# Two phases in place of three, a warm-up state by sums, PSUM in pairs, and noise added by DMAs: a state-space layer on 8 cores

## The chip, the cores and the metric

The kernel runs on the 8 NeuronCores of one Trainium2 chip as one program; the cores work on separate tokens and never exchange data. A core has TensorE (PE), VectorE (DVE), ScalarE (ACT) and GpSimd (POOL), which run their own instruction streams and wait for each other by semaphores; SyncE (SP) only issues DMAs. The metric is the device time of the slowest core in microseconds (us).

## What is computed

```python
xn = layernorm(x)                                   # x: (1, 16384, 1024)
delta = softplus(xn @ Wd.T + bd)
a_pos = softplus(a_log) + 0.0001                    # (1024, 16)
state = exp(-delta_t[:, None] * a_pos) * state + delta_t[:, None] * b_param * xn_t[:, None]   # for each token t
y_t = state.sum(-1)
real, imag = xn @ cos(theta + theta_noise), xn @ sin(phi + phi_noise)
out = x + (y @ Wo.T + bo) + sqrt(real**2 + imag**2)
```

## The kernel before, in words

The kernel runs on all 8 cores, each with 2048 tokens of its own and, ahead of them, the W = 128 tokens before (core 0: zeros). Tokens lie in NTILE = 17 tiles of P = 128; the D = 1024 features lie in 8 blocks of 128, counted by `dt`. Tile 0 is the warm-up tile: it has no output, it only brings the state to what it is where the core's tokens start.

**The scan.** For one block `dt` and one of the NST = 16 states `n`, tokens lie along the free dimension. A *step* `g` is one state of one *round*; a round is one entry of `ROUNDS` (phase, block, first and last column), 16 steps each. At step `g` ACT computes abar = exp(nega * delta) (L857) into one of NAB = 4 slots of `abar`, DVE runs the recurrence state = abar * state + vm over the columns (L879, `tensor_tensor_scan`) into one of NGR = 8 slots of `grot`, and LAG = 5 steps later PE multiplies that slot by a diagonal matrix of the parameter b (`bdg`, made on POOL, L220) and adds the 16 states up in PSUM (`emit_diag`, L786). After state 15 ACT copies the sum to `ybf` (L800). The input vm = delta * xn is put into PSUM by one DVE instruction for each block and phase (`emit_vm`, L422), into one of two buffers. The last state of a round is kept in `gcar` for the next phase by `carry` on ACT, four states at a time (L890).

Tokens are scanned in three phases of 768, 768 and 640 columns (`PTILES`, `PSTART`, `PLEN`), the 128 warm-up tokens among them in the first; one phase after the other goes through all 8 blocks: 24 units `u` = 8 * phase + `dt`. The first unit and the last are cut in two rounds, so that the scan can start early and end late: 26 rounds, 416 steps.

**The rest is hung on the steps.** The loop over `g` at L812 writes each engine's order by hand: `at(step, ...)` and `on_dve(step, ...)` run something at a step; `on_act` puts ACT work in a queue of which up to three pieces go behind each step's exponential; `on_pe` puts groups of matmuls in a queue that is served by a credit of columns (L817). This work is:

- `job_ln`, `emit_stats`, `emit_norm`: layer norm of a tile (statistics on DVE L237 to L240, the division on POOL L254), transposes on PE (L266), a copy to `xt` on ACT and from there a store to DRAM (`xnt`, read back as `x32` for vm) and a cast to `xnbf` on POOL (L467). The first six tiles are done before and during the first rounds (`startup_tile`, `startup_evac`).
- `job_wd`: xn times Wd in PSUM (L288), softplus by Exp and Ln on ACT (L301, L308).
- `job_trig`: two blocks of theta or phi and of their noise are loaded by SP, added on POOL (L493), and go through Sin on ACT (L503) into `cos_bf`, `sin_bf`. Sin needs another table than Exp: a table load before and one after. There are 8 such jobs.
- `job_ffn`: real and imaginary part of one tile (L549), each half squared on ACT (L565), added on POOL, root by Ln and Exp on ACT, x added on POOL (L584), the result stored to DRAM (`resd`).
- `job_out`: y times Wo of one tile in two halves (L616, L624), copied by ACT (L641), `resd` added on POOL (L649), stored to `out`. The last two tiles are added by DVE instead (`evac_tail`, L663).

PSUM has eight banks of 512 columns: three for the two vm buffers, two for y, and three single banks that all other matmuls take in turn (`next_bank`).

The step itself, which the argument needs most:

```python
            if g >= NAB:
                wait("scalar", "V", scan_v[g - NAB])
...
                wait("vector", "T", diag_t[g - NGR])
...
            wait("vector", "S", exp_s[g])
            wait("vector", "V", vm_ok[u])
```

## Time and profile before

| what | us |
|---|---|
| median of 3 runs (lowest, highest) | 744.34 (744.31, 745.23) |
| the profiled execution, its own time | 744.95 |
| its span on the slowest core (core 1), first to last instruction | 743.4 |
| spans of the 8 cores | 738.4 to 743.4 |
| busy in that span: DVE, ACT, PE, POOL | 683.6, 547.2, 470.6, 292.8 |

The trace is of one execution; its rows are read on core 1. Its own time is 1.55 above its span (what lies ahead of the first and behind the last instruction) and 0.6 above the median. "Busy" is the time in which at least one instruction of a group ran; since an engine's next instruction may begin before the one before has ended, busy time over count is somewhat less than the mean duration.

### The profile page before, as it was taken

How to read it: one execution, taken by the hardware profiler on the slowest of the kernel's cores; microseconds unless marked ns; L12 is line 12 of the kernel's file. 1: busy time of each engine (PE TensorE's matmuls, PEld its weight loads, DVE VectorE, ACT ScalarE, POOL GpSimd, SP SyncE). 2: the span in 40 equal slices, each digit the busy share in tenths (PEclk: the TensorE clock that was granted, in tenths of full speed). 3: DMA queues.
4: the chain of work that ended last, by engine and by line, in shares of the span. 5: the costliest groups of instructions: out<-in, count | busy, mean ns of one | idle time of the engine just before them, and what ended most of it. 6: DMA issues, size and time to landing. Idle time of an engine off the chain costs nothing.

```text
span 743.4 us, 8685 instructions; the slowest of 8 cores (738.4 to 743.4 us)
## 1 busy us (share of the span) xinstructions
PE 470.6 (63%) x2120; PEld 211.5 (28%) x2120; DVE 683.6 (92%) x512; ACT 547.2 (74%) x838; POOL 292.8 (39%) x138
## 2 busy tenths in 40 slices
PE   2555553544535656976866876767778687764592
PEld 1312220211202322432423333333334333331140
DVE  4559999999999999999999999999999999999931
ACT  3458977868878777777779787886787778877730
POOL 1751553454254872244544345231333333332030
PEclk9996665766656898889999999888889999995596
DMA  8398419854251103234143152310322313232023
GB/s 236 113 206 247 122 70 218 222 169 119 77 158 47 59 4 104 78 132 161 40 135 123 69 164 79 103 46 29 104 85 103 131 60 107 75 104 105 2 111 116
DMA packets 40081, 82.43 MB, mean 111 GB/s; under 512 B 2656, under 2 KB 20192, under 8 KB 40032
## 3 DMA queue, kind: packets, MB, share of 16 engines
q1 hardware_dynamic: 37984, 77.94, 32.4%
q0 software_dynamic: 2048, 3.93, 3.7%
q8 instruction: 19, 0.31, 0.2%
q14 instruction: 30, 0.25, 0.1%
HBM read 60.10 MB, written 25.69 MB: 115 GB/s over the span
## 4 chain that ended last, share of the span: by engine, by line
DVE 34%; PE 22%; ACT 19%; issue 19%; DMA 3%; POOL 2%; DVEq 1%; ACTq 0%; POOLq 0%; SPq 0%
DVE grot L879 30%; ACT abar L857 10%; PE ps L549 6%; PE ps L786 6%; PE ps L288 5%; PE ps L624 5%; ACT spe L301 2%; DVE ps L422 1%; ACT ybf L800 1%; DMA wk<-resd 1%; DVE bn L237 1%; DVE bn L238 1%; DMA xs<-xin 1%; DMA out<-wk 1%; ACT wk L565 1%
## 5 line engine op out<-in xcount | busy, mean ns | idle before, releaser
L879 DVE TENSOR_TENSOR_SCAN grot<-abar,gcar,ps 128x768 bf16<-128x768 f32 (+3 forms) x416 | 629.3, 1588 | 21.6 <-ACT abar L857 18.9
L857 ACT ACTIVATE abar<-delta,nega 128x768 f32<-128x768 f32 (+3 forms) x416 | 347.8, 850 | 119.4 <-DVE grot L879 116.9
L786 PE MATMUL ps<-grot,bdg 128*128 128x256 bf16 (+3 forms) x800 | 193.6, 348 | 230.6 <-DVE grot L879 163.9
L786 PEld LDWEIGHTS ps<-grot,bdg 128*128 128x128 bf16 x800 | 67.2, 102 | 350.5 <-issue 323.4
L288 PE MATMUL ps<-xnbf,wd_bf 128*128 128x384 bf16 (+1 forms) x384 | 85.2, 383 | 5.4 <-DVE xnbf L342 3.0
L254 POOL TENSOR_SCALAR xs<-xs,mv,rstd 128x1024 f32<-128x1024 f32 x11 | 44.3, 4027 | 81.4 <-DVE grot L879 73.0
L549 PE MATMUL ps<-cos_bf,xnbf 128*128 128x512 bf16 x256 | 70.0, 423 | 0.5 <-ACT wk L641 0.5
L584 POOL TENSOR_TENSOR wk<-wk 128x1024 f32<-128x1024 f32 x16 | 38.5, 2404 | 79.8 <-ACT wk L580 79.8
L549 PE MATMUL ps<-sin_bf,xnbf 128*128 128x512 bf16 x256 | 67.6, 412 | 0.0
L571 POOL TENSOR_TENSOR wk<-wk 128x1024 f32<-128x1024 f32 x16 | 38.3, 2394 | 74.2 <-ACT wk L565 74.2
L624 PE MATMUL ps<-wo_bf,ybf 128*128 128x512 bf16 x256 | 65.1, 400 | 0.0
L220 POOL TENSOR_SCALAR_AFFINE_SELECT bdg<-csts 128x2048 bf16<-128x2048 f32 x24 | 48.2, 2006 | 36.7 <-PE ps L786 33.4
L649 POOL TENSOR_TENSOR wk<-wk 128x1024 f32<-128x1024 f32 x14 | 33.0, 2355 | 67.2 <-ACT wk L641 67.2
L288 PEld LDWEIGHTS ps<-xnbf,wd_bf 128*128 128x128 bf16 x384 | 43.6, 115 | 41.6 <-issue 27.8
L493 POOL TENSOR_TENSOR wk<-wk 128x1024 f32<-128x1024 f32 x16 | 37.3, 2351 | 11.4 <-DMA wk<-thn 11.4
L565 ACT ACTIVATE wk<-ps 128x512 f32<-128x512 f32 x64 | 37.2, 582 | 4.6 <-PE ps L549 4.5
L549 PEld LDWEIGHTS ps<-cos_bf,xnbf 128*128 128x128 bf16 x256 | 26.5, 106 | 33.2 <-issue 11.1
L549 PEld LDWEIGHTS ps<-sin_bf,xnbf 128*128 128x128 bf16 x256 | 26.5, 105 | 32.2 <-issue 9.7
L624 PEld LDWEIGHTS ps<-wo_bf,ybf 128*128 128x128 bf16 x256 | 26.3, 103 | 30.2 <-issue 6.0
L301 ACT ACTIVATE spe<-ps,csts 128x384 f32<-128x384 f32 (+1 forms) x48 | 26.5, 552 | 10.8 <-PE ps L288 9.8
L467 POOL CAST xnbf<-xt 128x1024 bf16<-128x1024 f32 x11 | 11.4, 1037 | 51.4 <-ACT xt L460 34.7
L308 ACT ACTIVATE delta<-spe 128x384 f32<-128x384 f32 (+1 forms) x48 | 24.3, 507 | 4.4
(61 smaller groups left out, 314.0 us busy)
## 6 DMA issues: line engine op xcount, KB each, us to landing
wk<-xin SPq DMA_DIRECT2D x20, 512.0 KB, 6.3
resd<-wk SPq DMA_DIRECT2D x16, 512.0 KB, 3.0
wk<-resd SPq DMA_DIRECT2D x16, 512.0 KB, 4.9
out<-wk SPq DMA_DIRECT2D x14, 512.0 KB, 3.0
xs<-xin SPq DMA_DIRECT2D x13, 512.0 KB, 7.6
xnt<-xt SPq DMA_DIRECT2D x13, 512.0 KB, 3.8
x<-xnt SPq DMA_DIRECT2D x15, 384.0 KB, 7.4
wk<-tht SPq DMA_DIRECT2D x8, 512.0 KB, 9.2
```

The lines of the kernel that those rows point to most:

```text
L220: bdg_ok[u] = ("G", pool(lambda e: e.affine_select(out=dst, in_=src, pattern=[[0, NST], [-1, P]], base=0, channel_multiplier=1, compare_op ...
L254: fn = (lambda e: e.tensor_scalar(out=src, in0=src, scalar1=mv[:, 2 * i:2 * i + 1], scalar2=rstd[:, i:i + 1], op0=ALU.subtract, op1=ALU.mult))
L288: t = run("tensor", lambda e, k=k: e.matmul(ps[:, BANK[b]:BANK[b] + c1 - c0], wd_bf[:, dt * D + k * P:dt * D + (k + 1) * P], xnbf[:, k * T ...
L301: s1 = act(lambda e: e.activation(out=spe[:, c0:c1], in_=ps[:, BANK[b]:BANK[b] + c1 - c0], func=AF.Exp, bias=bdc_s[:, dt:dt + 1]))
L549: t = run("tensor", lambda e, k=k: e.matmul(ps[:, BANK[b]:BANK[b] + 512], xnbf[:, k * TTOT + j * P:k * TTOT + (j + 1) * P], mat[:, k * D + ...
L565: s_ = act(lambda e: e.activation(out=dst[:, h * 512:(h + 1) * 512], in_=ps[:, BANK[b]:BANK[b] + 512], func=AF.Square))
L571: g = pool(lambda e: e.tensor_tensor(out=r2, in0=r2, in1=i2, op=ALU.add))
L584: g2 = pool(lambda e: e.tensor_tensor(out=r2, in0=r2, in1=wks(sl), op=ALU.add))
L624: t = run("tensor", lambda e, k=k, sl=sl: e.matmul(ps[:, BANK[b]:BANK[b] + 512], ybf[:, sl * TP + c:sl * TP + c + P], wo_bf[:, k * D + h * ...
L786: diag_t[g] = run("tensor", lambda e, x0=x0, x1=x1: e.matmul(ps[:, Y0 + x0:Y0 + x1], bdg[:, (par * NST + n) * P:(par * NST + n + 1) * P], ...
L857: exp_s[g] = act(lambda e, a=a, ln=ln, par=par, c0=c0, c1=c1, dt=dt, n=n: e.activation(out=abar[:, a:a + ln], in_=delta[:, par * TP + c0:p ...
L879: scan_v[g] = dve(lambda e, gs=gs, a=a, ln=ln, par=par, c0=c0, c1=c1, dt=dt, n=n: e.tensor_tensor_scan(out=grot[:, gs:gs + ln], data0=abar ...
```

## The change

It does eleven things.

1. **Two phases.** After the 128 warm-up tokens come two phases of 1024 columns. `ROUNDS` has 20 entries: the first unit's columns 0 to 1152 in three rounds of 256, 384 and 512, then fourteen rounds of 1024, and the last unit in 512, 384 and 128. 320 steps.
2. **Warm-up state by sums** (`job_warm`). For blocks 1 to 7 the scan starts at column 128. The state there is the sum over the warm-up tokens of vm times exp(nega * (sum of the later deltas)): a short product with Wd and softplus, a reversed running sum by a DVE scan of 127 columns, a POOL product over 16 x 128 elements, one ACT exponential of 2048 elements, a second POOL product and a tree of POOL additions of 1024, 512, ... 16 elements.
3. **Fewer, wider buffers.** NAB 4 to 3, NGR 8 to 6, LAG 5 to 3, with slots of 1024 columns. One vm buffer in place of two: `emit_vm` now comes just ahead of the unit's first scan and waits for the last scan of the unit before.
4. **PSUM in pairs.** The work other than the scan takes two pairs of banks (`take_pair`, `pair_job`) in place of three single ones, and ACT empties a pair of 1024 columns by one instruction.
5. **Noise by DMAs** (`job_trig`). Theta or phi is loaded by SP; the noise is added onto it by an accumulating DMA that POOL issues. The 16 blocks are done in three batches of 5, 5 and 6, with one pair of table loads each; a batch's sines wait for its DMAs on ACT.
6. **Startup.** Tile 0 is loaded first. Two tiles (before: three) are done before the first scan, with casts by DVE straight from PSUM; tiles 2 to 8 follow at fixed steps, two of their divisions on ACT.
7. **The end.** For tiles 9 to 15 the first five blocks of y times Wo are multiplied early and added to `resd` in SBUF (`job_acc`); at the end only blocks 5 to 7 remain (`job_fin`). Tile 16 is done whole at the end. The last two tiles are added by DVE (`emit_fin_dve`).
8. Layer norm of tiles 9 to 16, all FFN work and the output of tiles 1 to 8 get other steps; FFN starts once the sines are done.
9. The ACT queue gets a credit, by cost and step, in place of three pieces a step; the PE credit is 1.35 columns for each ns of a step.
10. The carry is taken two states at a time, in 32 bits.
11. The startup's tiles lie in buffers that `wo_bf`, `cos_bf` and `sin_bf` take later.

The diff, cut to what the prediction speaks of:

```diff
-TP = 768
-PTILES = ((0, 6), (6, 12), (12, 17))
-PSTART = (0, 768, 1536)
-PLEN = (768, 768, 640)
-NGR = 8
-NAB = 4
+TP = 1024
+PB = (128, 1152)
+PTILES = ((1, 9), (9, 17))
+NGR = 6
+NAB = 3
 NYB = 12
-LAG = 5
+LAG = 3
...
-ROUNDS = ([(0, 0, 0, 384), (0, 0, 384, 768)]
-          + [(0, dt, 0, 768) for dt in range(1, 8)]
-          + [(1, dt, 0, 768) for dt in range(8)]
-          + [(2, dt, 0, 640) for dt in range(7)]
-          + [(2, 7, 0, 384), (2, 7, 384, 640)])
...
+ROUNDS = ([(0, 0, 0, 256), (0, 0, 256, 640), (0, 0, 640, 1152)]
+          + [(0, dt, 128, 1152) for dt in range(1, 8)]
+          + [(1, dt, 1152, 2176) for dt in range(7)]
+          + [(1, 7, 1152, 1664), (1, 7, 1664, 2048), (1, 7, 2048, 2176)])
...
+        def take_pair():
+            i = min((i for i in range(2) if pair_free[i] is not None), key=lambda i: pair_last[i])
+            wait_all("tensor", pair_free[i])
+            pair_free[i] = None
+            pair_n[0] += 1
+            pair_last[i] = pair_n[0]
             return i
...
+        load_x(0)
         l_cst = load("LI", csts[:], cst)
...
+        load_x(1)
...
+        for i in range(2, 9):
+            load_x(i)
...
+        def st_wd(t0, t1):
+            b = take_pair()
+            t = emit_wd(0, b, 0, t0, t1)
+            delta_ok[0] = emit_softplus(0, delta[:, t0:t1], b, t1 - t0, t, [])
...
+        for i in (0, 1):
+            st_stats(i)
+        for i in (0, 1):
+            st_norm(i, "vector")
...
+        for i in (0, 1):
+            v = st_cast_dve(i, tr[i][0], tr[i][1])
+            st_copy(i, tr[i][0], [("V", v)])
+        st_wd(0, 256)
...
+        st_stats(2)
+        st_norm(2, "vector")
+        st_stats(3)
...
+        st_norm(3, "scalar")
+        st_vm(0, 256)
+        v_r0 = [vm_ok[0]]
+        st_finish(2)
...
+        def pair_job(step, cols, parts, done, rank=2):
+            st = {}
+            def go(n):
+                if n == 0:
+                    st["b"] = take_pair()
+                st["t"] = parts[n](st["b"])
+                if n + 1 < len(parts):
+                    on_pe(now[0], cols, lambda: go(n + 1), 0)
+                else:
+                    done(st["b"], st["t"])
+            on_pe(step, cols, lambda: go(0), rank, True)
+        l32 = {}
...
         def emit_vm(u):
             p, par = u // 8, u % 2
             wait("vector", "S", delta_ok[u])
             wait("vector", f"L32{par}", l32[u])
-            if u >= 2:
-                wait("vector", "V", unit_scan_v[u - 2])
-            n = PLEN[p]
+            wait("vector", "V", unit_scan_v[u - 1])
+            sl = dslot(u, PB[p], PB[p] + TP)
             vm_ok[u] = dve(lambda e: e.tensor_tensor(
-                out=ps[:, par * TP:par * TP + n], in0=delta[:, par * TP:par * TP + n],
-                in1=x32[:, par * TP:par * TP + n], op=ALU.mult))
+                out=ps[:, 0:TP], in0=delta[:, sl], in1=x32[:, sl], op=ALU.mult))
...
+        def job_warm(u, step):
+            dt = u % 8
+            st = {}
+            wait("sync", xnt_ok[0][0], xnt_ok[0][1])
+            wait_all("sync", wm_last["x"])
+            st["x"] = load("LXW", wmx[:], xnt[dt, :, 0:P])
+            def done(b, t):
+                def sp():
+                    st["d"] = emit_softplus(dt, wmd[:], b, P, t, wm_last["d"])
+                    on_dve(now[0] + 2, later)
+                on_act(now[0] + 1, 650, sp)
+            def later():
+                wait("vector", "S", st["d"])
+                wait_all("vector", wm_last["s"])
+                v = dve(lambda e: e.tensor_tensor_scan(
+                    out=wms[:, P - 2::-1], data0=one1[:, 0:P - 1], data1=wmd[:, P - 1:0:-1],
+                    initial=0.0, op0=ALU.mult, op1=ALU.add))
+                wait("gpsimd", "V", v)
+                wait("gpsimd", "S", st["d"])
+                wait("gpsimd", "LXW", st["x"])
+                wait("gpsimd", "G", g_na)
+                wait("gpsimd", "G", warm_g.get(u - 1))
+                na = nega[:, dt * NST:(dt + 1) * NST].unsqueeze(2).to_broadcast([P, NST, P])
+                g = pool(lambda e: e.tensor_tensor(
+                    out=E3, in0=na, in1=wms[:].unsqueeze(1).to_broadcast([P, NST, P]),
+                    op=ALU.mult))
+                gx = pool(lambda e: e.tensor_tensor(out=wmx[:], in0=wmx[:], in1=wmd[:],
+                                                    op=ALU.mult))
+                wm_last["s"] = [("G", g)]
+                wm_last["d"] = [("G", gx)]
+                on_act(now[0] + 3, 1950, lambda: expo(g, gx))
+            def expo(g, gx):
+                wait("scalar", "G", g)
+                s = act(lambda e: e.activation(out=E, in_=E, func=AF.Exp))
+                at(now[0] + 3, lambda: reduce(s, gx))
+            def reduce(s, gx):
+                wait("gpsimd", "S", s)
+                wait("gpsimd", "G", gx)
+                g = pool(lambda e: e.tensor_tensor(
+                    out=E3, in0=E3, in1=wmx[:].unsqueeze(1).to_broadcast([P, NST, P]),
+                    op=ALU.mult))
+                wm_last["x"] = [("G", g)]
+                n = P // 2
+                while n >= 1:
+                    wait("gpsimd", "G", g)
+                    dst = E3[:, :, 0:n] if n > 1 else gcar[:, dt * NST:(dt + 1) * NST].unsqueeze(2)
+                    g = pool(lambda e, n=n, dst=dst: e.tensor_tensor(
+                        out=dst, in0=E3[:, :, 0:n], in1=E3[:, :, n:2 * n], op=ALU.add))
+                    n //= 2
+                warm_g[u] = g
+            pair_job(step, 1024, [lambda b: emit_wd(u, b, 0, 0, P)], done, 1)
...
+        def job_trig(batches, gap):
+            jobs = batches[0]
             toks = []
-            for (a, b_, dst, k, ub), (sa, sb) in pairs:
...
-                la = load(f"LW{sa}", wks(sa), a[k * P:(k + 1) * P, :])
-                lb = load(f"LW{sb}", wks(sb), b_[k * P:(k + 1) * P, :])
...
-            def add():
-                gs = []
-                for ((a, b_, dst, k, ub), (sa, sb)), (la, lb) in zip(pairs, toks):
-                    wait("gpsimd", f"LW{sa}", la)
...
-                    g = pool(lambda e, sa=sa, sb=sb: e.tensor_tensor(
-                        out=wks(sa), in0=wks(sa), in1=wks(sb), op=ALU.add))
...
-            def sines(gs):
-                for ((a, b_, dst, k, ub), (sa, sb)), g in zip(pairs, gs):
-                    wait("scalar", "G", g)
+            for m, (a, b_, dst, k, ub) in enumerate(jobs):
+                wait_all("sync", wk_free[m])
+                toks.append(load(f"LW{m}", wks(m), a[k * P:(k + 1) * P, :]))
+            def add(m):
+                a, b_, dst, k, ub = jobs[m]
+                wait("gpsimd", f"LW{m}", toks[m])
+                sem = f"LN{k if ub else 8 + k}"
+                toks[m] = (sem, run("gpsimd", lambda e: e.dma_start(
+                    out=wks(m), in_=b_[k * P:(k + 1) * P, :], accum_op=ALU.add), sem, 16))
+                if m == len(jobs) - 1:
+                    on_act(now[0] + 3, 2600 + 1100 * len(jobs), sines)
+            def sines():
+                for m, (a, b_, dst, k, ub) in enumerate(jobs):
+                    wait("scalar", toks[m][0], toks[m][1])
                     wait("scalar", "V", v_c)
-                    s_ = act(lambda e, dst=dst, k=k, ub=ub, sa=sa: e.activation(
-                        out=dst[:, k * D:(k + 1) * D], in_=wks(sa), func=AF.Sin,
+                    wait_all("scalar", xt_done)
+                    s_ = act(lambda e, dst=dst, k=k, ub=ub, m=m: e.activation(
+                        out=dst[:, k * D:(k + 1) * D], in_=wks(m), func=AF.Sin,
                         bias=(epsc[:, 1:2] if ub else 0.0), scale=1.0))
-                    wk_free[sa] = [("S", s_)]
+                    wk_free[m] = [("S", s_)]
                     trig_s[0] = s_
-            def adds():
-                gs = add()
-                on_act(now[0] + 4, lambda: sines(gs))
-            at(step, adds)
+                if len(batches) > 1:
+                    at(now[0] + gap, lambda: job_trig(batches[1:], gap))
+                else:
+                    trig_end()
+            for m in range(len(jobs)):
+                at(now[0] + 5 + m, lambda m=m: add(m))
...
+            pair_job(step, 3072, [lambda b, h=h: emit_wo(j, b, h, range(NEAR), True, True)
+                                  for h in range(2)], done)
...
+            def evac(b, t):
+                o, s_e = evac_o(b, t)
+                put_out(o, s_e, j, ASL[j], acc[j][0], acc[j][1])
+            pair_job(step, 1536, [lambda b, h=h: emit_wo(j, b, h, range(NEAR, 8), False, True)
+                                  for h in range(2)], done)
...
+        def emit_fin_dve(j, b, h, t):
...
+            v = dve(lambda e: e.tensor_tensor(
+                out=sl, in0=ps[:, PAIR[b] + h * 512:PAIR[b] + (h + 1) * 512], in1=sl,
+                op=ALU.add))
...
+        at(0, lambda: st_stats(4))
+        at(1, lambda: st_norm(4, "gpsimd"))
+        at(2, lambda: st_finish(3))
+        at(3, lambda: st_stats(5))
+        at(4, lambda: st_norm(5, "gpsimd"))
+        at(6, lambda: st_finish(4))
+        at(7, lambda: st_stats(6))
+        at(8, lambda: st_wd(256, 640))
+        at(9, lambda: st_norm(6, "scalar"))
+        at(11, lambda: st_stats(7))
+        at(12, lambda: st_norm(7, "gpsimd"))
+        at(12, lambda: st_finish(5))
+        at(15, lambda: st_stats(8))
+        on_dve(16, lambda: st_vm(256, 640))
+        at(17, lambda: st_finish(6))
+        at(18, lambda: st_norm(8, "scalar"))
+        at(20, lambda: st_finish(7))
+        at(22, lambda: st_finish(8))
+        at(25, lambda: st_wd(640, 1152))
...
+        for u in range(1, 16):
+            f = first[u - 1] if u > 1 else 33
+            at(f + 1, lambda u=u: emit_load32(u))
+            at(f, lambda u=u, f=f: job_wd(u, f))
+            at(f + 6, lambda u=u: emit_bdg(u))
+            on_dve(first[u], lambda u=u: emit_vm(u))
+        for dt in range(1, 8):
+            s = first[dt] - 26 if dt > 1 else 23
+            at(s, lambda dt=dt, s=s: job_warm(dt, s))
...
+        cuts = (0, 5, 10, 16)
+        at(34, lambda: job_trig([trig_jobs[a:b] for a, b in zip(cuts, cuts[1:])], 1))
...
+        def trig_end():
+            emit_bo3()
+            s0 = now[0] + 2
+            for n, j in enumerate(range(1, 17)):
+                s = s0 + ((243 - s0) * n) // 16
+                at(s, lambda j=j, s=s: job_ffn(j, s))
...
+        for n, i in enumerate(range(9, 17)):
+            s = 42 + 11 * n
+            at(s, lambda i=i, s=s: job_ln(i, s + 5, "gpsimd"))
+        for n, j in enumerate(range(1, 9)):
+            s = 166 + 9 * n
+            at(s, lambda j=j, s=s: job_out(j, s))
+        for n, j in enumerate(range(9, 17)):
+            at(254 + n, lambda j=j: job_acc_load(j))
+            if j < 16:
+                at(256 + 3 * n, lambda j=j, s=256 + 3 * n: job_acc(j, s))
+        for n, j in enumerate(range(9, 13)):
+            s = 288 + LAG + 1 + 3 * n
+            at(s, lambda j=j, s=s: job_fin(j, s))
+        for n, j in enumerate(range(13, 15)):
+            s = 304 + LAG + 1 + 2 * n
+            at(s, lambda j=j, s=s: job_fin(j, s))
...
+            yev = emit_diag(g - LAG) if g >= LAG else None
+            credit = min(credit + 1.35 * step_ns(g), 5000.0)
```

## Rows read from the trace of the kernel before

**Rows 1.** The page: busy us of each engine, share of the span, instructions.

```profile
PE 470.6 (63%) x2120; PEld 211.5 (28%) x2120; DVE 683.6 (92%) x512; ACT 547.2 (74%) x838; POOL 292.8 (39%) x138
```

**Rows 2.** Groups by line and shape (busy us, mean ns | idle before).

```profile
L879 DVE TENSOR_TENSOR_SCAN grot<-abar,gcar,ps 128x768 bf16<-128x768 f32 x240 | 412.3, 1792 | 2.8 <-ACT abar L857 1.7 <-ACT gcar L890 1.1
L857 ACT ACTIVATE abar<-delta,nega 128x768 f32<-128x768 f32 x240 | 221.1, 932 | 81.1 <-DVE grot L879 80.8
L879 DVE TENSOR_TENSOR_SCAN grot<-abar,gcar,ps 128x640 bf16<-128x640 f32 x112 | 162.2, 1528 | 0.8 <-ACT abar L857 0.8
...
L879 DVE TENSOR_TENSOR_SCAN grot<-abar,gcar,ps 128x384 bf16<-128x384 f32 x48 | 44.4, 997 | 14.6 <-ACT abar L857 13.1 <-ACT gcar L890 1.4
...
L879 DVE TENSOR_TENSOR_SCAN grot<-abar,gcar,ps 128x256 bf16<-128x256 f32 x16 | 10.7, 737 | 3.4 <-ACT abar L857 3.4
...
L857 ACT ACTIVATE abar<-delta,nega 128x256 f32<-128x256 f32 x16 | 7.8, 505 | 1.7 <-DVE grot L879 1.4
```

**Rows 3.** Timeline of DVE, 0 to 75 us (start, duration; in brackets idle before, releaser).

```profile
8.24 0.68 DVE L238 BATCH_NORM_STATS2 bn<-xs 128x6 f32<-128x512 f32 x1
9.02 0.21 DVE L240 BATCH_NORM_AGGREGATE mv<-bn 128x2 f32<-128x12 f32 x1
...
29.78 1.92 DVE L879 TENSOR_TENSOR_SCAN grot<-abar,gcar,ps 128x384 bf16<-128x384 f32 x2 [1.81 <-ACT abar L857]
...
44.68 9.16 DVE L879 TENSOR_TENSOR_SCAN grot<-abar,gcar,ps 128x384 bf16<-128x384 f32 x10 [7.72 <-ACT abar L857]
```

**Rows 4.** Timeline of all engines, 712 to 744 us: the end.

```profile
716.14 0.75 DVE L879 TENSOR_TENSOR_SCAN grot<-abar,gcar,ps 128x256 bf16<-128x256 f32 x1 [0.20 <-ACT abar L857]
...
717.50 1.89 PE L624 MATMUL ps<-wo_bf,ybf 128*128 128x512 bf16 x8
...
728.38 3.47 PE L624 MATMUL ps<-wo_bf,ybf 128*128 128x512 bf16 x8
```

**Rows 5.** All instructions of line 422 (duration ns min/median/max).

```profile
L422 DVE TENSOR_TENSOR ps<-delta,x x23: 806/942/2535, 70.4 to 681.8; 128x768 f32<-128x768 f32 x15, 128x640 f32<-128x640 f32 x8
```

**Rows 6.** Groups by line, all shapes: vm on DVE, and POOL's longest.

```profile
L254 POOL TENSOR_SCALAR xs<-xs,mv,rstd 128x1024 f32<-128x1024 f32 x11 | 44.3, 4027 | 81.4 <-DVE grot L879 73.0 <-ACT rstd L248 8.4
...
L493 POOL TENSOR_TENSOR wk<-wk 128x1024 f32<-128x1024 f32 x16 | 37.3, 2351 | 11.4 <-DMA wk<-thn 11.4
...
L422 DVE TENSOR_TENSOR ps<-delta,x 128x768 f32<-128x768 f32 (+1 forms) x23 | 25.4, 1105 | 0.0
```

**Rows 7.** Timeline, 274 to 280 us: a vm beside POOL.

```profile
275.49 2.35 POOL L584 TENSOR_TENSOR wk<-wk 128x1024 f32<-128x1024 f32 x1 [2.51 <-ACT wk L580]
276.13 2.54 DVE L422 TENSOR_TENSOR ps<-delta,x 128x768 f32<-128x768 f32 x1
```

**Rows 8.** Timeline of all engines, 0 to 46 us: what the start waits for.

```profile
27.88 7.54 POOL L254 TENSOR_SCALAR wk<-wk,mv,rstd 128x1024 f32<-128x1024 f32 x2 [2.82 <-ACT lnv L245]
...
39.85 2.72 PE L288 MATMUL ps<-xnbf,wd_bf 128*128 128x384 bf16 x8 [2.34 <-POOL xnbf L342]
```

**Rows 9.** Timeline, 138 to 160 us: one of the eight sine jobs.

```profile
138.07 1.28 ACT L503 ACT_TABLE_LOAD   x1
139.37 2.19 ACT L503 ACTIVATE cos_bf<-wk,epsc 128x1024 bf16<-128x1024 f32 x2
...
142.87 0.94 ACT L857 ACTIVATE abar<-delta,nega 128x768 f32<-128x768 f32 x1
...
143.91 10.34 DVE L879 TENSOR_TENSOR_SCAN grot<-abar,gcar,ps 128x768 bf16<-128x768 f32 x6 [1.67 <-ACT abar L857]
```

**Rows 10.** DMA issues: KB each, median us from issue to landing.

```profile
wo_bf<-wot POOLq DMA_DIRECT2D x1, 2048.0 KB, 31.5
wd_bf<-wdl POOLq DMA_DIRECT2D x7, 256.0 KB, 11.6
out<-wk SPq DMA_DIRECT2D x4, 256.0 KB, 2.2
```

**Rows 11.** Busy time by stretch (PE, weight loads, DVE, ACT, POOL, granted clock, DMA).

```profile
560.00:620.00 60.00, 47.04 (x242) 21.99 (x240) 60.00 (x43) 46.99 (x69) 20.59 (x10) 0.94 0.29 105
```

835 lines of the change are left out of this document (431 added, 404 removed).

## The prediction

> **What bounds the kernel now.** I read the page first, then the groups by line and shape, then the timelines of the start, of a sine job and of the end. The page shows DVE busy for 683.6 of 743.4 us, 92%, ahead of ACT with 74% [rows 1]. The groups say with what: 416 scans take 629.3 of it (the 240 of 768 columns 412.3, the 112 of 640 columns 162.2), and before scans of 768 and 640 columns DVE idles 2.8 and 0.8 us in total [rows 2]. So from about 75 to 710 us the time is DVE's work, and ACT, PE and POOL count only where they make a scan wait. The rest lies at the two ends. At the start the first scan begins at 29.78 us, and gaps of up to 7.72 us follow while tiles 3 to 5 arrive [rows 3]. At the end the last scan is over at 716.9 us and the span at 743.4, so 26.5 us of it hold two tiles of output [rows 4].
>
> Measurements of this kernel tell a difference of about 0.2% from none. The sum below is made against the profiled span of 743.4; the execution's own time is 1.55 more, 744.95, which is 0.6 above the median of 744.34.
>
> **Scans: -40.3 us.** Busy time over count is 1.718 us at 768 columns, 1.448 at 640, 0.925 at 384, 0.669 at 256 [rows 2]. The slope is 2.11 ns a column between the upper two and 2.04 between 384 and 640, so 1024 columns give 2.24 to 2.26; I take 2.25, and 1.19 for 512, 0.41 for 128 (0.669 less 128 columns). After: 224 x 2.25 + 32 x 1.19 + 32 x 0.925 + 16 x 0.669 + 16 x 0.41 = 589.0, against 629.3. Some 29 us of this are the 14,336 columns of warm-up that seven blocks no longer scan, 11 are the fixed part of 96 fewer scans. Bounds: 3 either way.
>
> **vm: 0.** It has a median of 0.942 and a minimum of 0.806 us at 768 and 640 columns [rows 5], which gives 1.20 at 1024: 15 x 1.20 and 9 pieces of about 0.3 are 20.7, against 27.0 (25.4 [rows 6] and six pieces), or -6.3. But mean and median of the 23 differ by 0.16 us, in all 4 us, and one of them shows why: started 0.64 us after a POOL addition, it took 2.54 us and ended 0.83 after POOL did [rows 7]. It has two operands in SBUF, as the warm-up scan has, and the change gives POOL products of 2048 elements in phase 0: at 2.351 us for 1024 elements [rows 6] they last 4.7. Of the 22 such DVE instructions I expect 6 us of this, bounds 2 and 14.
>
> **Waits of DVE on itself: +5.1.** With one vm buffer, vm waits for the last scan before it and the next scan for vm, 15 times two. Back to back a DVE instruction starts some 0.07 us before the one before has ended; behind a wait on DVE's own semaphore it started 0.10 after it (8.92 to 9.02 [rows 3]). That is 0.17 x 30. No reason excludes it; the lower bound is half.
>
> **Warm-up scans: +2.9**, 7 x 0.41. Their POOL chain is 4.7 + 4.7 + 5.5 us for the tree, 15 us a unit. A unit takes DVE some 39 us, and POOL's other work in it (1.5 divisions at 4.0 us [rows 6] with their casts, one `bdg`, DMA issues) I estimate at 11, so it is hidden from the second block on; if POOL were full, each unit's first scan would wait for it. The 16 additions of 2.35 us [rows 6] that leave POOL were hidden under scans too and give nothing, nor do the 16 noise loads that leave SP's queue; POOL now issues them, and in the first batch some stand behind a warm-up product.
>
> **First scan: -4, and +1.5 for one more tile's statistics behind it.** Tile 0's load is issued first, but DVE, PE and ACT still do the same chain for two tiles; the second wait on ACT, the third tile's cast and a 384-wide product become a 256-wide one, and two more tiles' statistics stand ahead of the scan. Stepping through it with the durations of the start I come to 25.8 us. Bounds 23 and 30.
>
> **Startup rounds: +2.3.** Before, the 48 scans of 384 columns idle 14.6 us [rows 2], 1.81 of it ahead of the very first [rows 3], so 12.8 behind it. After, the first round is 16 x 0.67 us, and `st_wd(256, 640)` at step 8 stands in ACT's and PE's order ahead of the next exponentials. It needs tiles 2 to 4, and POOL must divide tiles 4 and 5 in turn first (7.54 us for two, then casts; the product of 8 x 384 columns took 2.72 [rows 8]). I count 8 us of DVE idle there, 3 at `st_wd(640, 1152)`, and 4 at the first warm-up, where ACT's exponential waits for a 4.7 us POOL product with only three scans of 0.93 us ahead. 15 in all, bounds 8 and 24.
>
> **Sines: +12.8.** This is the dearest part. ACT is in order: behind a batch stand the exponentials, softplus and the copies of y, and DVE waits for the exponentials. The job of 2 sines took ACT from 138.07 to 142.87, and with four slots DVE idled 1.67 us [rows 9]; other jobs cost next to nothing. After, three slots cover 3 x 2.25 = 6.75 us, of which two exponentials of 1.14 us (1.138 by the line through 0.921 at 768 and 0.488 at 256 columns [rows 2]) must come off. A batch of five cosines is 2 x 1.30 + 5 x 1.1 = 8.1 us and costs 1.14 + 8.1 + 1.14 - 6.75 = 3.6; the batch of six 4.7; the first falls at step 46 among scans of 1.19 us, where it costs 0.70 + 8.1 + 0.70 - 3.57 = 5.9. With 0.3 for a late DMA that is 14.5, against 1.7 before. That 10 of 16 table loads go saves ACT 13 us, off the path. The Trainium skill, "ScalarE: Activation LUTs", section "What ACT_TABLE_LOAD costs", gives a switch about 2.66 us, a load of 1283 ns and a drain of 1380 ns. The rows agree with the load, but the sine starts 1.30 us after the load did, so no drain shows between them; by the page the six switches would cost about 8 us more.
>
> How long an accumulating DMA takes no row shows. The nearest are POOL's own: 11.6 us for 256 KB written, and 31.5 for 2 MB [rows 10]. The last of a batch may take about 12 us (three steps of 2.25, a table load and four sines) before ACT waits longer than counted, so by the first row it just fits. By the second, taken whole, each batch waits 19 us more. I take the first, since its size is nearer (512 KB), and keep both. The Trainium skill, "DMA: Bandwidth & Descriptors", "Anatomy of one DMA — SWDGE (gpsimd) path", has 2 us and the bytes over 436 GB/s, 3.2 us for 512 KB, at which nothing would wait and the last rival below falls away; the rows are several times that, in a loaded stretch.
>
> **The end: -16, and +1.6 in the last rounds.** The last scan is followed by its diagonal product and the copy of y, 0.8 us; tile 15's rest, 6 products at 0.236 (8 took 1.89 [rows 4]), 1.4; tile 16 whole, 18 products, 4.2; the DVE addition, 0.7; the store, 2.2 [rows 10] and its issue 0.4: about 10 in place of 26.5. If TensorE falls to its lower clock, as where 8 products took 3.47 [rows 4], it is 15. I take 10.5. The two loads and two stores in series that fill the old end are gone, because `resd` is already in SBUF. In the last two rounds ACT has six copies of 1024 columns (a sine of that size takes 1.1 [rows 9]) to fit between short exponentials: 5 us lost against the 3.4 of the 256-wide scans [rows 2].
>
> **Lag between ACT and PE: +4.** `LAG` 3 and work queued on ACT one step after its product (before: two) leave ACT waiting for PE more often. I take 4, bounds 0 and 20.
>
> **Sum:** -40.3 - 0.3 + 5.1 + 2.9 - 4 + 1.5 + 2.3 + 12.8 - 16 + 1.6 + 4 = -30.4, so a span of 713.0 and a time of 714.5 us, 4.0% less than the median.
>
> **Rivals.**
>
> *The shallower buffers cost little: 695.* The sines hide behind statistics and vm on DVE (as most jobs do now), the start packs as written, ACT's lag is nothing: 11 + 4.5 + 4 off the sum. For it: 352 wide scans with 3.6 us of idle time under the same kind of schedule [rows 2]. Against it: three slots are 6.75 us of cover only when ACT is fully ahead.
>
> *ACT waits for PE throughout: 734.* The lag costs 20 in place of 4, with FFN and output at their densest (steps 175 to 243). Against it: there PE must do some 4200 columns in 2.36 us, 1780 a us; from 560 to 620 us it now does 640 + 320 + 1092 + 838 columns per 1.52 us, 1900 a us, with DVE busy for all 60 us [rows 11].
>
> *The warm-up sums come late: 739.* If POOL takes twice as long over broadcast operands, 30 us and the other 11 exceed a unit's 39 us, and seven units wait about 3.5 us each, 25 in all. The change then gives back what it saved in columns. POOL's affine_select with a broadcast source and its additions speak for the normal rate.
>
> *ACT stands empty at each switch of tables for as long again as the load: 722.* Six times 1.28 us of the load [rows 9] are 7.7 more. Against it: the sine follows the load at once.
>
> *The accumulating DMAs hold ACT: 771, slower.* Each batch waits 19 us more by the 2 MB row. It decides from 22 us between the last issue and its landing: 10 us beyond the 12 that are covered, three times, eat the 30.
>
> **Chances.** Forecast 0.58, little cost 0.20, ACT behind PE 0.07, late sums 0.06, empty switches 0.02, late DMAs 0.07. Faster by over 0.2%: all but the last, less 0.02 for late sums that eat the whole gain: 0.91; within 0.2%: 0.02; slower: 0.07. The forecast's own range is 702 to 727. The range for 8 in 10 takes in most of the first rival and the second: 692 to 738.
>
> **What would show it.** Right: 320 scans with some 589 us of busy time; first scan near 26 us, the last near 704, about 10 us behind it; three gaps of 4 to 6 us on DVE, each behind a batch of sines; a gap of some 4 us and one of some 3 in the first two rounds; vm with 0.1 us ahead and behind it. Wrong: POOL's product of 2048 elements far from 4.7 us, an accumulating DMA that lands 20 us after its issue, DVE idle on ACT in the steady stretch by more than 10 us, or a scan of 1024 columns away from 2.25 us.

## The result, and the profile after

The changed kernel takes 759.55 us (median; 758.40 to 761.55), the kernel before beside it 744.79. The ratio is 1.0198, with a 95% interval of 1.0169 to 1.0226: **slower by 2.0%**, where 714.5 and a range of 692 to 738 were forecast. The profiled execution took 758.74, with a span of 757.2 on core 3, against 743.4 before. The forecast span was 713.0, so 44 us are to be found.

The page's first part, of the kernel after (as [rows 1]):

```profile
span 757.2 us, 7272 instructions; the slowest of 8 cores (751.5 to 757.2 us)
PE 472.0 (62%) x1800; PEld 187.0 (25%) x1800; DVE 652.1 (86%) x420; ACT 511.6 (68%) x658; POOL 358.7 (47%) x209
```

DVE's work fell by 31.5 us, and the span grew by 13.8: DVE now idles 105 us where it idled 60. The groups of DVE by line and shape, of the kernel after (as [rows 2]; busy us, mean ns | idle before and what ended it):

```profile
L1110 DVE TENSOR_TENSOR_SCAN grot<-abar,gcar,ps 128x1024 bf16<-128x1024 f32 x224 | 504.7, 2325 | 40.6 <-ACT gcar L1122 32.6 <-ACT abar L1080 6.2 <-DVE ps L494 0.9
L1110 DVE TENSOR_TENSOR_SCAN grot<-abar,gcar,ps 128x512 bf16<-128x512 f32 x32 | 38.1, 1258 | 11.7 <-ACT abar L1080 11.5
L1110 DVE TENSOR_TENSOR_SCAN grot<-abar,gcar,ps 128x384 bf16<-128x384 f32 x32 | 30.1, 994 | 12.0 <-ACT gcar L1122 9.3 <-ACT abar L1080 2.6
L494 DVE TENSOR_TENSOR ps<-delta,x 128x1024 f32<-128x1024 f32 x15 | 18.7, 1246 | 1.6
L1110 DVE TENSOR_TENSOR_SCAN grot<-abar,gcar,ps 128x256 bf16<-128x256 f32 x16 | 11.5, 740 | 14.5 <-ACT abar L1080 7.5 <-ACT gcar L1122 7.0
L1110 DVE TENSOR_TENSOR_SCAN grot<-abar,gcar,ps 128x128 bf16<-128x128 f32 x16 | 6.3, 459 | 4.7 <-ACT abar L1080 4.7
L533 DVE TENSOR_TENSOR_SCAN wms<-one,wmd 128x127 f32<-128x127 f32 x7 | 5.9, 842 | 0.0
L407 DVE TENSOR_TENSOR ps<-delta,sin_f 128x128 f32<-128x128 f32 x4 | 5.2, 1364 | 0.0
```

The wide scans cost what was forecast (504.7 / 224 = 2.253 us, against 2.25), but 40.6 us of idle time stand before them. Half of that is one gap. The timeline of DVE after, 184 to 236 us (start, duration, in brackets the idle time before):

```profile
184.96 1.78 DVE L533 TENSOR_TENSOR_SCAN wms<-one,wmd 128x127 f32<-128x127 f32 x1
186.66 2.32 DVE L1110 TENSOR_TENSOR_SCAN grot<-abar,gcar,ps 128x1024 bf16<-128x1024 f32 x1
196.76 13.54 DVE L1110 TENSOR_TENSOR_SCAN grot<-abar,gcar,ps 128x1024 bf16<-128x1024 f32 x6 [7.79 <-ACT gcar L1122]
210.41 1.23 DVE L494 TENSOR_TENSOR ps<-delta,x 128x1024 f32<-128x1024 f32 x1
...
233.57 4.59 DVE L1110 TENSOR_TENSOR_SCAN grot<-abar,gcar,ps 128x1024 bf16<-128x1024 f32 x2 [20.43 <-ACT gcar L1122]
```

The gap is put down to ACT, so ACT's timeline is read next, same stretch:

```profile
193.15 1.06 ACT L648 ACTIVATE sin_f<-wk 128x1024 bf16<-128x1024 f32 x1 [2.38 <-DMA wk<-phn]
...
203.68 1.15 ACT L1080 ACTIVATE abar<-delta,nega 128x1024 f32<-128x1024 f32 x1 [1.00 <-DVE grot L1110]
230.45 1.91 ACT L553 ACTIVATE wk<-wk 128x2048 f32<-128x2048 f32 x1 [25.62 <-POOL wk L542]
232.26 1.13 ACT L1080 ACTIVATE abar<-delta,nega 128x1024 f32<-128x1024 f32 x1
```

ACT stood 25.6 us at unit 4's warm-up exponential, and with it all exponentials queued behind. It waited for POOL's warm-up product (L542), whose input, the warm-up scan, was over at 186.74. What POOL did instead, its timeline in the same stretch:

```profile
200.91 1.03 POOL L902 CAST bo<-wk 128x1024 bf16<-128x1024 f32 x1 [10.68 <-DMA wk<-bo]
...
210.62 3.73 POOL L898 TENSOR_SCALAR wk<-wk,csts 128x1024 f32<-128x1024 f32 x1 [0.18 <-POOL wk L907]
...
225.75 1.04 POOL L913 CAST bo<-wk 128x1024 bf16<-128x1024 f32 x1
226.75 3.60 POOL L542 TENSOR_TENSOR wk<-nega,wms 128x2048 f32<-128x2048 f32 x1
```

This is `emit_bo3`, which splits the output bias into three bf16 rows. The change calls it at the end of the sines. Its load takes slots 3 to 5 and so waits for the last sine (194.2); POOL, in order, stands 10.7 us at it, then runs its 12 operations until 226.8, and only then the product that ACT, and so DVE, waits for.

The end came as forecast. The last scans and the last two additions on DVE after (as [rows 4]):

```profile
743.17 3.08 DVE L1110 TENSOR_TENSOR_SCAN grot<-abar,gcar,ps 128x128 bf16<-128x128 f32 x8 [1.13 <-ACT abar L1080]
...
752.24 0.69 DVE L874 TENSOR_TENSOR wk<-ps,wk 128x512 f32<-128x512 f32 x1 [2.21 <-PE ps L764]
754.12 0.69 DVE L874 TENSOR_TENSOR wk<-ps,wk 128x512 f32<-128x512 f32 x1 [1.18 <-PE ps L764]
```

From the last scan's end (746.25) to the span's end it is 10.95 us, where it was 26.5.

### The profile page after: what moved, and what is told of

The parts are those of the page before. It is cut to its first block, busy times and chain, and to the rows that moved or that the text cites. A ratio compares the mean times of both kernels' runs of the same rounds, so it can differ in the third digit from the quotient of the medians.

```text
span 757.2 us, 7272 instructions; the slowest of 8 cores (751.5 to 757.2 us)
## 1 busy us (share of the span) xinstructions
PE 472.0 (62%) x1800; PEld 187.0 (25%) x1800; DVE 652.1 (86%) x420; ACT 511.6 (68%) x658; POOL 358.7 (47%) x209
## 4 chain that ended last, share of the span: by engine, by line
DVE 30%; issue 20%; ACT 15%; PE 14%; POOL 12%; DMA 7%; DVEq 0%; ACTq 0%; SPq 0%; POOLq 0%
DVE grot L1110 27%; ACT abar L1080 8%; PE ps L327 4%; DMA wk<-xin 3%; PE ps L764 3%; PE ps L1029 3%; PE ps L696 3%; POOL wk L567 2%; POOL wk L559 2%; ACT wk L712 2%; POOL wk L542 1%; DMA wk<-thn 1%; POOL wk L898 1%; DMA wk<-phn 1%; ACT delta L338 1%
## 5 line engine op out<-in xcount | busy, mean ns | idle before, releaser
L1110 DVE TENSOR_TENSOR_SCAN grot<-abar,gcar,ps 128x1024 bf16<-128x1024 f32 (+4 forms) x320 | 590.6, 1912 | 83.4 <-ACT gcar L1122 48.9
L1080 ACT ACTIVATE abar<-delta,nega 128x1024 f32<-128x1024 f32 (+4 forms) x320 | 308.0, 977 | 104.6 <-DVE grot L1110 102.7
L1029 PE MATMUL ps<-grot,bdg 128*128 128x512 bf16 (+2 forms) x544 | 192.1, 433 | 226.0 <-DVE grot L1110 205.0
L327 PE MATMUL ps<-xnbf,wd_bf 128*128 128x512 bf16 (+3 forms) x320 | 80.6, 410 | 32.0 <-ACT xt L609 25.3
L717 POOL TENSOR_TENSOR wk<-wk 128x1024 f32<-128x1024 f32 x16 | 37.7, 2354 | 97.4 <-ACT wk L712 97.4
L696 PE MATMUL ps<-cos_f,xnbf 128*128 128x512 bf16 x256 | 74.1, 448 | 2.0 <-ACT sin_f L648 2.0
L764 PE MATMUL ps<-wo_f,ybf_f 128*128 128x512 bf16 x256 | 67.7, 407 | 0.0
L730 POOL TENSOR_TENSOR wk<-wk 128x1024 f32<-128x1024 f32 x16 | 37.7, 2356 | 59.9 <-ACT wk L726 47.5
L696 PE MATMUL ps<-sin_f,xnbf 128*128 128x512 bf16 x256 | 60.2, 380 | 0.1
L712 ACT ACTIVATE wk<-ps 128x1024 f32<-128x1024 f32 x32 | 32.4, 1012 | 19.5 <-PE ps L696 19.1
L567 POOL TENSOR_TENSOR wk<-wk 128x1024 f32<-128x1024 f32 (+5 forms) x42 | 38.3, 912 | 6.4 <-POOL wk L567 0.5
L790 POOL TENSOR_TENSOR wk<-wk 128x1024 f32<-128x1024 f32 x12 | 28.2, 2354 | 19.0 <-ACT wk L780 19.0
L542 POOL TENSOR_TENSOR wk<-nega,wms 128x2048 f32<-128x2048 f32 x7 | 25.2, 3607 | 15.8 <-DVE wms L533 15.8
L696 PEld LDWEIGHTS ps<-sin_f,xnbf 128*128 128x128 bf16 x256 | 24.9, 98 | 31.4 <-issue 2.1
L780 ACT ACTIVATE wk<-ps 128x1024 f32<-128x1024 f32 x21 | 21.3, 1015 | 8.6 <-PE ps L764 4.1
```

The source lines that it names most:

```text
L327: t = run("tensor", lambda e, k=k: e.matmul(ps[:, PAIR[b] + c:PAIR[b] + c + t1 - t0], wd_bf[:, dt * D + k * P:dt * D + (k + 1) * P], xnbf[ ...
L567: g = pool(lambda e, n=n, dst=dst: e.tensor_tensor(out=dst, in0=E3[:, :, 0:n], in1=E3[:, :, n:2 * n], op=ALU.add))
L696: t = run("tensor", lambda e, k=k: e.matmul(ps[:, PAIR[b] + h * 512:PAIR[b] + (h + 1) * 512], xnbf[:, k * TTOT + j * P:k * TTOT + (j + 1) ...
L712: s_ = act(lambda e: e.activation(out=dst, in_=ps[:, PAIR[b]:PAIR[b] + D], func=AF.Square))
L717: g = pool(lambda e: e.tensor_tensor(out=r2, in0=r2, in1=i2, op=ALU.add))
L730: g2 = pool(lambda e: e.tensor_tensor(out=r2, in0=r2, in1=wks(sl), op=ALU.add))
```

## The experiments

Theory after the result: the bias chain in POOL's order is worth some 20 us, the sines and the start are dearer than counted, and the rest of the sum holds. Rivals: POOL is simply too full in phase 0; the accumulating DMAs are the price; wider steps are worse by themselves. Times are medians, beside 744.9 to 745.9 for the kernel before.

**1. The bias chain left out**

```diff
         def trig_end():
-            emit_bo3()
...
+        bo3_z = pool(lambda e: e.memset(bo3[:], 0.0))
```

> The changed kernel without the chain that splits the output bias into three bf16 rows: no load of the bias, none of its 12 POOL operations; bo3 is zeroed once at the start (the bias that is passed is zero). Theory: these 12 operations and the load stand in POOL's order ahead of unit 4's warm-up product from 190 to 227 us, ACT's warm-up exponential waits 25.6 us for that product, every exponential behind it too, and DVE idles 20.4 us. Then the time falls by 17 to 21, to 739 to 743, POOL starts that product within 3 us of its scan's end, and no gap of DVE over 5 us is left after the sines. Rival: POOL is simply too full in phase 0 and the warm-up sums come late whatever stands ahead of them. Then the time falls by less than 8, to 752 or more, and the gap moves to a later unit's warm-up exponential.

740.61 us, ratio 0.9929 (0.9903 to 0.9955): 18.9 less than 759.55. Unit 4's product now starts right behind the division that precedes it, and ACT's exponential (L554 here) does not wait. POOL in this kernel, from 186 us, then ACT, 204 to 207 us:

```profile
186.74 4.95 POOL L299 TENSOR_SCALAR xs<-xs,mv,rstd 128x1024 f32<-128x1024 f32 x1
190.50 4.76 POOL L543 TENSOR_TENSOR wk<-nega,wms 128x2048 f32<-128x2048 f32 x1
```
```profile
204.16 1.15 ACT L1080 ACTIVATE abar<-delta,nega 128x1024 f32<-128x1024 f32 x1 [0.99 <-DVE grot L1110]
205.21 1.89 ACT L554 ACTIVATE wk<-wk 128x2048 f32<-128x2048 f32 x1
```

The theory holds and the rival (752 or more) falls. No gap over 3.1 us is left behind the sines, but vm grew from 18.7 to 24.9 us in all (run 9 comes to this).

**2. The bias chain kept, but late**

```diff
-            emit_bo3()
...
+        at(140, lambda: emit_bo3())     # in xs and slots 6, 7; one POOL operation every second step
```

> The whole computation; the bias chain stays, but is issued from step 140 on, one POOL operation in every second step, when the last warm-up sum is done, in xs and slots 6 and 7 in place of slots 3 to 5. Theory (its place in POOL's order costs, not its work): as the run without the chain, 739 to 743. Rival (28 us of work more on POOL cost wherever they lie): 745 to 755.

742.16, ratio 0.9959 (0.9944 to 0.9974). The place in POOL's order was the cost; the work itself shows as some 1.5 us (742.16 against 740.61). With this alone the change is faster than the kernel before, by 0.4%, but still above the forecast range.

**3. No warm-up sums**

```diff
-            at(s, lambda dt=dt, s=s: job_warm(dt, s))
```

> The changed kernel without the seven warm-up chains (blocks 1 to 7 of phase 0 start from a zero state; this leaves out part of the computation); the bias chain stays where the change put it. Theory: nobody now waits for what stands behind the chain in POOL's order, so the 20.4 us go as without the chain, and with them the two waits of 2.9 and 2.0 us for a warm-up product at the start, 4 us of vm pieces that were held beside POOL, and seven warm-up scans (2.9 us): 33 us less, 723 to 731. Rival (the bias chain also holds the bdg, the divisions or the noise behind it, so its price stays): 737 to 745.

718.67, ratio 0.9645 (0.9602 to 0.9688): 40.9 less, more than the 33 that were expected. Against run 1 the warm-up sums cost 21.9. The groups and gaps of the two traces say where: warm-up scans 5.4 us, the four vm pieces of columns 640 to 1152 4.3 (5.2 to 0.9), vm 5.0, a division of layer norm on DVE 1.6 (2.4 to 0.8), DVE's idle time 7.9 (80.0 to 72.1). The gaps behind the sines alone shrink by 7.6 (19.1 to 11.5): POOL issues the noise DMAs behind its own sums (rows under run 9). Of the bias chain's gap 3.9 us are left here, in which ACT waits for an FFN addition that now stands behind the chain.

**4. No noise**

```diff
-                sem = f"LN{k if ub else 8 + k}"
-                toks[m] = (sem, run("gpsimd", lambda e: e.dma_start(
-                    out=wks(m), in_=b_[k * P:(k + 1) * P, :], accum_op=ALU.add), sem, 16))
+                toks[m] = (f"LW{m}", toks[m])
```

> As the run without the bias chain, and the 16 accumulating DMAs of the noise are left out too (the angles are theta and phi alone); batches, steps and table switches stay. It divides the 20.5 us that DVE idles beside the three batches of sines into waits for the DMAs and the length of a batch. Theory: ACT's 10 us of waits inside the batches (3.7, 1.6 and 5.1) are the DMAs', and what remains is the length of 5 or 6 sines and two table loads over three buffers of exponentials, the 14 us of the forecast or less: 6 to 10 us below the run without the chain, 730 to 736. Rival: the batches cost by their length alone and the waits for DMAs overlap table loads: within 3 us of the run without the chain.

729.15, ratio 0.9781 (0.9751 to 0.9811), 11.5 below run 1, a little more than the 6 to 10 expected. The gaps behind the batches fell from 10.1, 2.2 and 6.8 to 5.4, 1.7 and 3.9 us. These 11.0 us are what batches of 5, 5 and 6 cost by length; 8.1 are late DMAs. Another 2.5 us came off the warm-up scans (5.4 to 3.0); two of those that had taken 1.5 to 1.8 us no longer met work of POOL's and took 0.4.

**5 to 7. Small batches, a fourth buffer, both** (all with the late bias chain)

```diff
-        cuts = (0, 5, 10, 16)
+        cuts = (0, 3, 6, 9, 12, 14, 16)     # slots 0-2, 3-5 in turn; sines 6 steps after the noise
```
```diff
-NGR = 6
-NAB = 3
+NGR = 5
+NAB = 4
```

> The whole computation: the bias chain late as in the run before (742.2), and the sines in six batches of 3, 3, 3, 3, 2 and 2 that take slots 0 to 2 and 3 to 5 in turn; a batch is loaded right behind the sines two batches before it, so its noise is issued 6 steps before its sines in place of 3. Theory: in the run with the late bias chain DVE idled 9.5, 3.2 and 7.3 us before the exponential behind a batch, for its length and for DMAs that came late. A batch of three is 2.6 us of table loads and 3.2 of sines, over a cover of 6.75 less two exponentials 1.3 us each at most; 2 to 6 us are left of the 19.9, so 726 to 731. Rival (a fixed price for each batch, of table loads or waits, so that six cost more than three): 742 or more. Rival (the noise DMAs stand behind POOL's warm-up products whenever they are issued): 736 to 741.

> The whole computation: the bias chain late, batches of 5, 5 and 6 as the change has them, but four buffers of exponentials in place of three (paid for with five buffers of scan results in place of six, and a row of ones that lies in an unused part of ybf). Theory: a fourth buffer covers 2.25 us more of each batch and 1.2 us more in the rounds of 512, so 5 to 7 us less than the late bias chain alone, 735 to 738. Rival: the waits are for DMAs that come in absolute time, and DVE, which has gone further, waits as long; or the missing buffer of scan results makes DVE wait for TensorE: 740 to 745.

> The whole computation: the small batches and the four buffers together, with the late bias chain. Theory: nothing of the sines is left on DVE's path, and the stretch from 120 us to the last rounds has under 4 us of idle time: 724 to 729, 0 to 3 below the small batches alone. Rival (each repairs something else): 720 or less.

733.61 (0.9839 to 0.9868), 736.65 (0.9878 to 0.9911) and 728.63 (0.9749 to 0.9798). Small batches gain 8.6, with 9.1 us of gaps left; the expected 726 to 731 was missed because vm lost 5.4 at the same time (26.1 to 31.5 us). The fourth buffer gives 5.5, the size that was expected, but only 2.8 of it at the batches (19.9 to 17.1): there ACT waits for DMAs, as the rival said, and where the rest lies is not shown. Both together give 13.5, about their sum (8.6 and 5.5). That is inside the expected 724 to 729, but not for the reason given there: gaps of 1.9, 3.2 and 1.1 us are left at the sines.

**8. Unit 1's warm-up moved**

```diff
-                on_act(now[0] + 3, 1950, lambda: expo(g, gx))
+                on_act(now[0] + (5 if dt < 3 else 3), 1950, lambda: expo(g, gx))
...
-            s = first[dt] - 26 if dt > 1 else 23
+            s = first[dt] - 26 if dt > 1 else 26
```

> As the run with small batches and four buffers, and unit 1's warm-up three steps later (26 in place of 23), with the warm-up exponentials of units 1 and 2 queued two steps later, so that ACT does not reach them before POOL's product is done and POOL's sums do not lie beside the vm pieces of columns 640 to 1152. Theory: those four pieces took 5.2 us beside POOL's product over 2048 elements, 1.2 without; the two waits of 2.9 and 2.0 us for the warm-up product go: 5 to 8 us below the run it is built on, 717 to 722. Rival (the pieces are slow for another reason, or the first unit's sums now come late and its first scan waits): no gain, 724 or more.

734.68 (0.9850 to 0.9879): 6 slower than the run it is built on, as the rival had it. DVE idles 3.3 us less, but vm takes 40.4 us instead of 27.0. Five units' vm now lay beside POOL's weighted product. One of them, on DVE and on POOL in this kernel:

```profile
195.62 4.93 DVE L494 TENSOR_TENSOR ps<-delta,x 128x1024 f32<-128x1024 f32 x1
```
```profile
194.96 4.51 POOL L559 TENSOR_TENSOR wk<-wk,wmx 128x2048 f32<-128x2048 f32 x1 [0.81 <-ACT wk L553]
```

vm starts at 195.62, POOL ends at 199.47, vm at 200.55, 1.08 later. It should have taken 1.23.

**9. Sums moved off vm**

```diff
-        on_dve(32, lambda: st_vm(640, 1152))
+        on_dve(25, lambda: st_vm(640, 1152))
...
-            s = first[dt] - 26 if dt > 1 else 23
+            s = first[dt] - (24 if dt == 4 else 22) if dt > 1 else 23
```

(on run 7; the load of `wmx` is issued a step later too.)

> The whole computation: as the run with small batches and four buffers (728.6), but the warm-up chains of units 2 to 7 start two to four steps later, so that POOL's weighted product and sums of unit u come 3 to 5 steps behind the vm of unit u-1 and not on it, and the vm pieces of columns 640 to 1152 are done at step 25, ahead of unit 1's products, and not at 32. Theory (a DVE product of two operands in SBUF does not run beside a POOL operation with two operands in SBUF, but waits for its end): in the run this is built on, 15 vm took 27.0 us (18.5 at 1.23 each) and the four pieces 5.2 (1.2); both come down to within 3 us of these: 8 to 12 us less, 717 to 721. Rival (vm is longer for what DMAs move at that time, or the later sums are late for their units' first scans): 726 or more.

**721.46**, ratio 0.9682 (0.9666 to 0.9699): 7.2 below run 7, just outside the expected span and far from the rival's. vm took 22.7 us in all, one of them 5.4, and the four pieces 0.9. With run 15 (721.54) it is the fastest version that computes everything: 3.2% below the kernel before, 5.0% below the change as made. Its largest gap (6.6 us) shows the noise again: ACT waits inside the third batch of sines (two cosines and a sine; the expectation of run 11 calls it the second), in this kernel,

```profile
139.06 1.15 ACT L649 ACTIVATE cos_f<-wk,epsc 128x1024 bf16<-128x1024 f32 x1
144.37 1.15 ACT L649 ACTIVATE cos_f<-wk,epsc 128x1024 bf16<-128x1024 f32 x1 [4.16 <-DMA wk<-thn]
148.25 1.06 ACT L649 ACTIVATE sin_f<-wk 128x1024 bf16<-128x1024 f32 x1 [2.72 <-DMA wk<-phn]
```

while POOL had issued these DMAs only behind unit 2's product and sums, which stood behind a division that waited for ACT:

```profile
116.34 3.79 POOL L298 TENSOR_SCALAR xs<-xs,mv,rstd 128x1024 f32<-128x1024 f32 x1 [9.51 <-ACT rstd L279]
120.09 0.86 POOL L639 DMA_DIRECT2D wk<-thn  x1
120.77 4.76 POOL L559 TENSOR_TENSOR wk<-wk,wmx 128x2048 f32<-128x2048 f32 x1
125.67 6.07 POOL L567 TENSOR_TENSOR wk<-wk 128x1024 f32<-128x1024 f32 x6
...
134.61 0.90 POOL L639 DMA_DIRECT2D wk<-thn  x1
135.17 1.22 POOL L639 DMA_DIRECT2D wk<-phn  x1
```

**10, 12, 14. What on POOL holds vm** (all on run 8)

```diff
-                    out=E3, in0=E3, in1=wmx[:].unsqueeze(1).to_broadcast([P, NST, P]),
-                    op=ALU.mult))
+                    out=E3, in0=E3, scalar1=1.0, scalar2=None, op0=ALU.mult))
...
+                    # run 12: scalar1=idn_s[:, 0:1]; run 14: that, as two halves of 1024 plain columns
```

(the sums are changed in the same way.)

> As the run with unit 1's warm-up moved (734.7), with the same places and order, but POOL's weighted product and its sums each read one operand in place of two (a multiplication by 1.0 of the same shape, which leaves the weighting and the sums out of the warm-up: part of the computation). By the row of the masked copies, 3.1 us for 1024 elements, POOL is longer at it than with two operands (2.35). In the run this is built on, five vm of 4.5 to 5.7 us started within POOL's product of two operands; 15 took 40.4 us, 18.5 at 1.23 each. Theory (it is the second operand in SBUF that shuts DVE's product out): vm returns to 1.2 to 1.5 us each, 18 to 22 us less: 713 to 718. Rival (POOL's being busy on SBUF is enough): vm stays at 2 us or more each and the time within 4 us of 734.7 or above it.

> As the run in which POOL's sums read one operand (732.5), but the factor is a column with one number for each partition in place of the constant 1.0 (the weighting and sums of the warm-up are left out as there, and the values differ). Theory A (it is the form that counts: in eleven kernels so far all 12 vm that started within POOL's division or masked copy, which take their factors from columns, took 1.23 us, while each of the 26 that started within a product or sum of two operands ended about 1.08 us after POOL did): the five vm of 3.6 to 4.8 us fall to 1.2 to 1.4, 12 to 16 us less: 716 to 721. Theory B (any POOL operation of 5 us that reads SBUF shuts vm out; the divisions were met late or by chance): vm as there and 730 to 735.

> As the run in which POOL multiplies by a column (733.2), but the 2048 elements in two operations of 1024 with plain rows, the shape of the masked copies that vm ran beside in 1.23 us (weighting and sums left out as there). There four vm of 3.7 to 4.9 us began within the one operation of 5.4. Theory A (shape or length decides whether vm is shut out): the vm beside the halves take 1.2 to 1.4 us, 720 or less. Theory B (each half shuts vm out till its own end): vm of 1.3 to 3 us, 723 to 730.

732.50, 733.21 and 726.23. Neither one operand in place of two nor the form of the factor frees vm: the theory of run 10 and theory A of run 12 fell, four vm still took 3.6 to 4.9 us. One of them in run 12, and POOL beside it:

```profile
199.32 4.17 DVE L494 TENSOR_TENSOR ps<-delta,x 128x1024 f32<-128x1024 f32 x1
```
```profile
198.69 5.45 POOL L559 TENSOR_SCALAR wk<-wk,csts 128x2048 f32<-128x2048 f32 x1 [0.84 <-ACT wk L553]
```

With halves, two of the five vm that had been held took 1.23 and three 1.6 to 2.3, as theory B has it, and so has the time. Read together with all other traces (slowest core of the changed kernel and of runs 1 to 12, 14 and 15): 73 vm began within a POOL operation of two operands. Of these 63 took longer than 1.24 us, and each ended 1.08 to 1.10 us after POOL's end; the other ten began in its last 0.13 us and took 1.23. The six beside a multiplication of 2048 elements by one factor ended 0.63 to 0.65 *before* POOL's end. The 19 within a division or masked copy of 1024 elements began 0.97 us or more after its start and took 1.23. So POOL shuts vm out for part or all of an operation, and for a short time only where it reads 1024 elements of one operand. (On the eleven kernels of that moment the expectation's 12 and 26 cases are 14 and 49.)

**13. vm with one operand in SBUF** (on run 8)

```diff
-                out=ps[:, 0:TP], in0=delta[:, sl], in1=x32[:, sl], op=ALU.mult))
+                out=ps[:, 0:TP], in0=delta[:, sl], in1=ps[:, 0:TP], op=ALU.mult))
```

> As the run with unit 1's warm-up moved (734.7), where five vm of 4.5 to 5.7 us lay beside POOL's products; here the second operand of vm is read from PSUM (its own old contents) in place of x32 in SBUF, with the same shape, place and waits (x is thereby left out of the scans' input). Theory (DVE's second operand in SBUF is what has to wait for POOL): all 15 vm take 1.2 to 1.4 us whatever POOL does, 18 to 22 us less: 712 to 717. Rival (DVE waits for POOL there whatever it reads, or vm waits for a transfer or a semaphore): vm stays at 2 us or more on average and the time at 728 or above.

718.87, ratio 0.9642 (0.9619 to 0.9664): 15.8 less. The group of vm and one instance of it, and POOL beside it, in this kernel:

```profile
L495 DVE TENSOR_TENSOR ps<-delta,ps 128x1024 f32<-128x1024 f32 x15 | 18.4, 1229 | 1.6
```
```profile
196.90 1.23 DVE L495 TENSOR_TENSOR ps<-delta,ps 128x1024 f32<-128x1024 f32 x1
```
```profile
196.23 4.53 POOL L560 TENSOR_TENSOR wk<-wk,wmx 128x2048 f32<-128x2048 f32 x1 [0.81 <-ACT wk L554]
```

All 15 take 1.23 us, beside the same POOL products. It is DVE's second operand in SBUF that waits. vm fell by 22.0 us; DVE idled 5.0 more, which is why 15.8 and not 22 came off, less than expected. The Trainium skill says so in "SBUF — State Buffer", "Who interferes with whom": a DVE instruction with two SBUF inputs contends with a GpSimd instruction that reads SBUF; the contention is an exclusive lock, and the order of issue decides who is blocked. The traces agree: POOL came first, and vm ended 1.08 us or more after a POOL operation of two operands; beside one of one operand it got in before POOL's recorded end.

**11 and 15. Further gaps of run 9**

```diff
-                    on_act(now[0] + 6, 2600 + 1100 * len(jobs), sines)
+                    on_act(now[0] + (12 if n == 1 else 6), 2600 + 1100 * len(jobs), sines)
...
-            at(f, lambda u=u, f=f: job_wd(u, f))
+            at(f + (3 if u == 1 else 0), lambda u=u, f=f: job_wd(u, f))
...
-            s = first[dt] - (24 if dt == 4 else 22) if dt > 1 else 23
+            s = first[dt] - ({3: 24, 4: 24, 5: 21}.get(dt, 22)) if dt > 1 else 23
```

> The whole computation: as the run with POOL's sums off vm (721.5), with its three largest gaps in phase 0 taken up. There ACT stood 4.2 and 2.7 us inside the second batch of sines for noise whose DMAs POOL had issued behind unit 2's sums (DVE idle 6.6): that batch is now queued three steps later. DVE idled 5.2 us at 90.3 behind the copy of y, which waited 4.7 for TensorE's 16 products of unit 1's delta ahead of the diagonal ones: these are now issued three steps later, in the next round. One vm took 5.4 us beside unit 5's product: units 3 and 5 shifted by a step or two. Theory (these are the causes): 8 to 13 us less, 708 to 714, so that the forecast of 714.5 is reached once the steps that it had left out are mended. Rival (what is cleared there is waited for elsewhere, as when unit 1's warm-up was moved): 717 or more.

> The whole computation: the run with POOL's sums off vm (721.5), and of the three edits that gave 726.3 together only one: unit 5's warm-up starts one step later, so that its product does not meet unit 4's vm (5.4 us there). Theory: 3 to 5 us less, 716 to 719. Rival (its sums then come late, or the places of others shift): 721 or more.

726.29 (0.9720 to 0.9761) for all three, 721.54 (0.9668 to 0.9697) for unit 5 alone: the times are the rivals' both times. But run 11 does not test its first cause. Batches are counted from 0, so `n == 1` is the second, which had not waited; its table load moved from 120.4 to 123.9 us. The batch with the waits is the third, which the edit leaves where it was: it began at 137.4 us (137.8 in run 9) and waited 3.8 and 3.9. What the gap of 6.6 us is worth stays open. The second edit did not help: ACT stood 5.2 us for TensorE again. The third made a warm-up product late, for which ACT stood 4.8. In run 15 unit 4's vm fell from 5.4 to 2.6, and 3.4 us of idle time came at 270.7, where ACT had stood 7.0 us for an FFN addition of POOL's. In phase 0 POOL, ACT and TensorE each run in a fixed order with little slack, and a piece that is moved meets another.

## Why the prediction was wrong

**The step that failed is the one on the warm-up sums' place on POOL**: "POOL's other work in it (1.5 divisions at 4.0 us [rows 6] with their casts, one `bdg`, DMA issues) I estimate at 11, so it is hidden from the second block on". That list leaves out `emit_bo3`, which the diff moves from step 124 to `trig_end`, into the midst of the warm-up chains: a load that waits for the last sine, and 12 POOL operations, 25.8 us from the first of them to unit 4's product, 36.5 with the wait. With them the unit's POOL work no longer fits in 39 us. It cost 20.4 us of DVE's idle time and 18.9 us of time (run 1). In the kernel before, the same operations ran from 243.4 to 268.7 us with no POOL product on ACT's way, and cost DVE no idle time. POOL there, and the busy time of DVE in that stretch (length, busy us, count, then granted clock and DMA):

```profile
243.39 1.04 POOL L699 CAST bo<-wk 128x1024 bf16<-128x1024 f32 x1 [7.48 <-DMA wk<-bo]
...
267.66 1.04 POOL L710 CAST bo<-wk 128x1024 bf16<-128x1024 f32 x1
```
```profile
240.00:270.00 30.00, 30.00 (x19) 0.83 0.16 49
```

The rival "the warm-up sums come late" (739) had the place right and the mechanism wrong: it had POOL twice as slow over broadcast operands, and POOL is not (3.6 and 4.5 us alone, against 4.7 taken).

The other terms, against the forecast span of 713.0:

| term | forecast | after | difference |
|---|---|---|---|
| bias chain on POOL | not counted | 20.4 | +20.4 |
| sines, three batches | 14.5 | 9.35 + 3.40 + 7.79 = 20.5 | +6.0 |
| rounds at the start, behind the first scan | 15 | 10.8 + 9.3 + 2.4 = 22.5 | +7.5 |
| vm with its pieces and what POOL holds | 20.7 + 6 | 18.7 + 6.5 | -1.5 |
| warm-up scans | 2.9 | 5.9 | +3.0 |
| scans | 589.0 | 590.7 | +1.7 |
| last rounds, idle | 5 | 4.7 + 2.7 = 7.4 | +2.4 |
| ACT and PE lag: other idle time at 1024 columns | 4 | 40.6 - 31.6 - 2.5 = 6.5 | +2.5 |
| self-waits of DVE | 5.1 | 2.5 + 1.6 = 4.1 | -1.0 |
| first scan; end | 25.8; 10.5 | 26.28; 10.95 | +0.9 |

They make 41.9 of the 44.2. (31.6 is the bias chain's gap and the two later batches, 2.5 is 15 times 0.17 behind vm, and at the start 3.67 ahead of the first scan, 2.7 of the 12.0 that belong to the last rounds, and the first batch's 9.35 are taken off.)

**Right:** the cost of a wide scan, vm at 1.23 us where it is alone (forecast 1.20), the 0.17 us behind vm, the end, and ACT and TensorE in the steady stretch: from 440 to 680 us DVE is busy for 238.8 of 240 us, so the rival in which ACT waits for TensorE throughout is out. (Its own figures, 20 in place of 4, would have made it 730.5 and not 734.) That wider steps are worse by themselves is out too: the scans took 590.7 us in place of 629.3. The rival of empty table switches fell: a load begins at 104.95, the sine at 106.25, and in the same batch it is the DMAs that ACT waits for. ACT after, 104 to 117 us (as [rows 9]):

```profile
104.95 1.28 ACT L648 ACT_TABLE_LOAD   x1
106.25 3.23 ACT L648 ACTIVATE cos_f<-wk,epsc 128x1024 bf16<-128x1024 f32 x3
110.16 1.15 ACT L648 ACTIVATE cos_f<-wk,epsc 128x1024 bf16<-128x1024 f32 x1 [0.68 <-DMA wk<-thn]
114.34 1.15 ACT L648 ACTIVATE cos_f<-wk,epsc 128x1024 bf16<-128x1024 f32 x1 [3.04 <-DMA wk<-thn]
115.50 1.28 ACT L1080 ACT_TABLE_LOAD   x1
116.80 1.76 ACT L1080 ACTIVATE abar<-delta,nega 128x512 f32<-128x512 f32 x2
```

**Mis-sized: the sines.** The length of a batch was overestimated (11.0 by run 4, forecast 14.2), the DMAs underestimated (8.1, forecast 0.3). An accumulating DMA lands 9.0 us after its issue in the median, 13.9 at most, so the bound taken from 256 KB was the right one of the two. That the issue itself stands behind POOL's warm-up work the prediction says of the first batch, but gives it no price.

**Right in sum, wrong in place: POOL beside vm.** Six us were set aside for it; after the change it was 4.0 at the four pieces of columns 640 to 1152 and 3.0 at the warm-up scans, and nothing at the 15 vm. That was luck of position: as soon as a gap ahead of them was mended, they took 24.9 to 40.4 us instead of 18.5 (runs 1, 2 and 4 to 8; 19.9 in run 3, which has no warm-up sums).

**The start** was stepped through for 8, 3 and 4 us. What it met and what it missed, in DVE's timeline after:

```profile
59.94 1.92 DVE L1110 TENSOR_TENSOR_SCAN grot<-abar,gcar,ps 128x384 bf16<-128x384 f32 x2 [1.45 <-ACT gcar L1122]
64.15 1.92 DVE L1110 TENSOR_TENSOR_SCAN grot<-abar,gcar,ps 128x384 bf16<-128x384 f32 x2 [2.29 <-ACT gcar L1122]
...
71.41 1.01 DVE L1110 TENSOR_TENSOR_SCAN grot<-abar,gcar,ps 128x384 bf16<-128x384 f32 x1 [2.09 <-ACT abar L1080]
...
79.29 1.92 DVE L1110 TENSOR_TENSOR_SCAN grot<-abar,gcar,ps 128x384 bf16<-128x384 f32 x2 [2.93 <-ACT gcar L1122]
81.12 5.20 DVE L407 TENSOR_TENSOR ps<-delta,sin_f 128x128 f32<-128x128 f32 x4
```

Foreseen were the wait of 2.9 us for unit 1's warm-up product (4 us) and that of 2.1 at `st_wd(640, 1152)` (3 us). Not foreseen were the two of 1.45 and 2.3 us ahead of them and some 2.3 in the 512-wide round, and the first round lost 10.8 in place of 8. No run took the start apart further; its 256-wide gaps are the same 14.5 us in every kernel tried.

**The rest of the sum was right in kind, not in size.** Without the failed step the change stands at 740.6 (run 1) or 742.2 us (run 2), still above the forecast range of 692 to 738: what is left is the sines, the start, and vm, which now meets POOL. It comes to 721.5, inside the range and with the start's 7 us still lost, only with the chain late, small batches, four buffers and the sums off vm together, and the last three alter the change that was forecast.

## What to carry to other kernels

A function that moves takes all that it issues into the order of every engine it issues on; list them, and ask of each queue what stands behind it *now* and who waits for that, even if the function was free where it stood. A new chain over three engines (DVE, POOL, ACT and back) makes each of their queues part of the critical path. And a DVE product of two operands in SBUF has POOL's longest operation as its worst case: place it by POOL's timeline, and read its duration again after each edit, for a gain elsewhere moves it.

## What the runs showed of the hardware that was not expected

- Where vm was held by a POOL operation of two operands, it ended 1.08 to 1.10 us after that operation, 63 times of 63, and took up to 5.6 us instead of 1.23; with its second operand in PSUM it took 1.23 all 15 times (run 13). A warm-up scan, also of two operands in SBUF, took 1.91 us instead of 0.40 in the changed kernel and ended 0.28 after POOL's addition. The wait counts as busy time of DVE, so it is seen in an instruction's duration and not among the gaps.
- It goes the other way too: POOL's masked copy that began 0.2 us after a vm took 3.73 us, the next two 2.84.
- POOL's product with a broadcast operand in each input took 3.6 us for 2048 elements, the one with a single broadcast operand 4.5, about twice the 2.35 of 1024 elements without one. So broadcast operands did not slow POOL, contrary to the rival of the late sums.
